# Two stacked attention layers: the other half's sums as plain fp32 matmuls in two 64-partition halves of a bank

### What is the reference?

```python
# layer 0
xf = x.reshape(b, c, n)                                  # 4 x 256 x 4096
q = jnp.einsum('dc,bcn->bdn', q_weight, xf)              # d = 32
k = jnp.einsum('dc,bcn->bdn', k_weight, xf)
v = jnp.einsum('oc,bcn->bon', v_weight, xf)
attn = softmax(jnp.einsum('bdi,bdj->bij', q, k), axis=-1)
x = gamma[0] * jnp.einsum('bcj,bij->bci', v, attn) + x
# layer 1
f = jnp.einsum('bcn,oc->bon', xf, wf) + bf[:, None]      # 32 rows each
g = jnp.einsum('bcn,oc->bon', xf, wg) + bg[:, None]
h = jnp.einsum('bcn,oc->bon', xf, wh) + bh[:, None]
attn = softmax(jnp.einsum('bcq,bck->bqk', f, g), axis=-1)
x0 = jnp.einsum('bck,bqk->bcq', h, attn)
v = jnp.einsum('bcn,oc->bon', x0, wv) + bv[:, None]
x = v * gamma[0] + x
```

### What does the change do?

The other half's tiles are no longer split. `u_st` holds u once, in fp32, with 64 columns. The sums of two neighbouring key tiles are made together, when the odd one is there: the even tile's plain fp32 matmul writes partitions 0 to 63 of the bank `acc`, the odd tile's partitions 64 to 127. `take_sums` and `fold` add the halves as before. The splits of the own tiles stay as they were; `e_t` and `p_lo` have eight buffers in place of six, `p_hi` six that only own tiles take. A ring buffer waits by `SUMMED`, which counts a pair of the other half as one.

```diff
-RING = 6
+RING, HRING = 8, 6
...
+def order_of_sums():
+
+    done, count = {}, 0
+    for t, (unit, j) in enumerate(TILES):
+        if unit < NOWN:
+            count += 1
+            done[t] = count
+        elif j % 2:
+            count += 1
+            done[t] = done[SLOT[unit, j - 1]] = count
+    return done
...
-HI, LO = zip(*(WAYS[way] for way in SPLITS))
+HI, LO = zip(*(WAYS[way if unit < NOWN else "w"] for way, (unit, j) in zip(SPLITS, TILES)))
...
-        u_st = sb("u_st", [P, KT, P], F32R)
+        u_st = sb("u_st", [P, KT, 2 * D])
...
-        p_hi = sb("p_hi", [P, RING, QB], F32R)
+        p_hi = sb("p_hi", [P, HRING, QB], F32R)
...
                 else:
-                    if j == 0 and unit > NOWN:
+                    if j % 2 == 0:
+                        return
+                    eng.wait_ge(exp_ok, t + 1)
+                    if j == 1 and unit > NOWN:
                         eng.wait_ge(gsum_ok, 2 * (unit - NOWN) - 1)
-                    if HI[t] == "whole":
-                        mm = eng.matmul(acc[:, 0, :], u_st[:, j, :].bitcast(F32), e_t[:, t % RING, :],
-                                        start=(j == 0), stop=(j == KT - 1))
-                    else:
-                        eng.matmul(acc[:, 0, :], u_st[:, j, :], hi, start=(j == 0), stop=False)
-                        mm = eng.matmul(acc[:, 0, :], u_st[:, j, :], lo, start=False, stop=(j == KT - 1))
+                    for half in range(2):
+                        key = j - 1 + half
+                        mm = eng.matmul(acc[half * 2 * D:(half + 1) * 2 * D, 0, :], u_st[:, key, :],
+                                        e_t[:, SLOT[unit, key] % RING, :], start=(key < 2), stop=(key >= KT - 2))
                 mm.then_inc(pv_done, 1)
...
                 if t >= RING:
-                    eng.wait_ge(pv_done, t - RING + 1)
+                    eng.wait_ge(pv_done, SUMMED[t - RING])
...
                 if HI[t] == "act":
+                    if OWN_NTH[t] >= HRING:
+                        eng.wait_ge(pv_done, SUMMED[OWN_TILES[OWN_NTH[t] - HRING]])
                     eng.wait_ge(exp_ok, t + 1)
...
-            def split_u(m):
-                for half in range(2):
-                    n = ARRIVAL[2 * m + half]
-                    tiles = slice(n * SUB, (n + 1) * SUB)
-                    eng.wait_ge(u_hi, 2 * m + 2)
-                    eng.tensor_tensor(u_st[:, tiles, 2 * D:4 * D],
-                                      acc_own[:, m % 2, half * C:(half + 1) * C].rearrange("p (t d) -> p t d", t=SUB),
-                                      u_st[:, tiles, 0:2 * D].bitcast(F32), ALU.subtract).then_inc(u_ok, 1)
```

More of the change, by code:

```diff
@@ L73 @@
 SLOT = {tile: t for t, tile in enumerate(TILES)}
+def order_of_sums():
[8 more added lines that the diff above has]
+    return done
+SUMMED = order_of_sums()
+OWN_TILES = [t for t, (unit, j) in enumerate(TILES) if unit < NOWN]
+OWN_NTH = {t: o for o, t in enumerate(OWN_TILES)}
 def kind_of(unit):
@@ L321, in build @@
         qk_psum, qk_hi, qk_lo = sem("qk_psum"), sem("qk_hi"), sem("qk_lo")
-        u_psum, u_hi, u_ok = sem("u_psum"), sem("u_hi"), sem("u_ok")
+        u_psum, u_ok = sem("u_psum"), sem("u_ok")
         xt_hi_ok, xt_ok = sem("xt_hi_ok"), sem("xt_ok")
@@ L421, in _ @@
                     eng.wait_ge(hi_ok[HI[t]], nth(HI, HI[t], t))
-                    eng.tensor_tensor(p_lo[:, t % RING, :], e_t[:, t % RING, :], p_hi[:, t % RING, :].bitcast(F32),
-                                      ALU.subtract).then_inc(lo_ok["pool"], 1)
+                    eng.tensor_tensor(p_lo[:, t % RING, :], e_t[:, t % RING, :],
+                                      p_hi[:, OWN_NTH[t] % HRING, :].bitcast(F32), ALU.subtract).then_inc(lo_ok["pool"], 1)
             for w in range(NOWN * NW):
@@ L513, in sums @@
                 unit, j = TILES[t]
-                hi, lo = p_hi[:, t % RING, :], p_lo[:, t % RING, :]
-                if HI[t] == "whole":
-                    eng.wait_ge(exp_ok, t + 1)
-                else:
+                if unit < NOWN:
+                    hi, lo = p_hi[:, OWN_NTH[t] % HRING, :], p_lo[:, t % RING, :]
                     eng.wait_ge(lo_ok[LO[t]], nth(LO, LO[t], t))
-                if unit < NOWN:
                     if t == 0:
@@ L739, in stack_hi, with keep_u @@
                     eng.activation(to[0:D, at(n)], st[r * D:(r + 1) * D, i % 2, :], ACT.Copy).then_inc(qk_hi, 1)
-            def split_u(m):
+            def keep_u(m):
                 eng.wait_ge(u_psum, m + 1)
@@ L744, in split_u @@
                     n = ARRIVAL[2 * m + half]
-                    eng.activation(u_st[:, n * SUB:(n + 1) * SUB, 0:2 * D],
-                                   acc_own[:, m % 2, half * C:(half + 1) * C], ACT.Copy).then_inc(u_hi, 1)
+                    eng.activation(u_st[:, n * SUB:(n + 1) * SUB, :],
+                                   acc_own[:, m % 2, half * C:(half + 1) * C], ACT.Copy).then_inc(u_ok, 1)
             def rowsum(k):
@@ L789, in hi @@
                 if HI[t] == "act":
+                    if OWN_NTH[t] >= HRING:
+                        eng.wait_ge(pv_done, SUMMED[OWN_TILES[OWN_NTH[t] - HRING]])
                     eng.wait_ge(exp_ok, t + 1)
-                    eng.activation(p_hi[:, t % RING, :], e_t[:, t % RING, :], ACT.Copy).then_inc(hi_ok["act"], 1)
+                    eng.activation(p_hi[:, OWN_NTH[t] % HRING, :], e_t[:, t % RING, :], ACT.Copy)\
+                       .then_inc(hi_ok["act"], 1)
             def stack1_hi(unit):
@@ L852, in _ @@
                 if i in (2, 4):
-                    split_u(i // 2 - 1)
+                    keep_u(i // 2 - 1)
             weights(0)
             put_max(0)
-            split_u(2)
+            keep_u(2)
             for t in range(AHEAD):
@@ L859, in _ @@
                 if t == 1:
-                    split_u(3)
+                    keep_u(3)
                 if t >= AHEAD - SPLIT_AHEAD:
@@ L951, in split @@
                 if HI[t] == "dve":
+                    if OWN_NTH[t] >= HRING:
+                        eng.wait_ge(pv_done, SUMMED[OWN_TILES[OWN_NTH[t] - HRING]])
                     eng.wait_ge(exp_ok, t + 1)
-                    single_port_copy(p_hi[:, slot, :], e_t[:, slot, :]).then_inc(hi_ok["dve"], 1)
+                    single_port_copy(p_hi[:, OWN_NTH[t] % HRING, :], e_t[:, slot, :]).then_inc(hi_ok["dve"], 1)
                 if LO[t] == "dve":
                     eng.wait_ge(hi_ok[HI[t]], nth(HI, HI[t], t))
-                    eng.tensor_tensor(p_lo[:, slot, :], e_t[:, slot, :], p_hi[:, slot, :].bitcast(F32),
+                    eng.tensor_tensor(p_lo[:, slot, :], e_t[:, slot, :], p_hi[:, OWN_NTH[t] % HRING, :].bitcast(F32),
                                       ALU.subtract).then_inc(lo_ok["dve"], 1)
@@ L968, in take_sums @@
                         else:
-                            eng.wait_ge(pv_done, SLOT[unit, KT - 1] + 1)
+                            eng.wait_ge(pv_done, SUMMED[SLOT[unit, KT - 1]])
                         eng.tensor_tensor(y[:, c, :], acc_own[:, c, :], r_all[:, 0, :], ALU.mult).then_inc(y_ok, 1)
                 else:
-                    eng.wait_ge(pv_done, SLOT[unit, KT - 1] + 1)
+                    eng.wait_ge(pv_done, SUMMED[SLOT[unit, KT - 1]])
                     eng.wait_ge(v_psum, CT * (idx + 1))
@@ L1066, in _ @@
                     stack_lo(i + 2)
-                if i in (2, 4):
-                    split_u(i // 2 - 1)
             maximum(0)
-            split_u(2)
             eng.wait_ge(w_in, 16 * W_LOADS)
@@ L1075, in _ @@
             for t in range(AHEAD):
-                if t == 1:
-                    split_u(3)
                 if t < SPLIT_AHEAD:
```

### What does the profiler show before the change?

How to read it: one execution, slowest core, us unless ns; L and a number is a source line. 1 busy time by engine, 2 the same in 40 slices (tenths; PEclk the granted TensorE clock), 3 DMA queues, 4 the chain that set the end, 5 groups by cost and what they waited for, 6 DMA issues and landing times.

```text
span 669.4 us, 7625 instructions; the slowest of 8 cores (662.0 to 669.4 us)
## 1 busy us (share of the span) xinstructions
PE 612.5 (91%) x2447; PEld 431.2 (64%) x2447; DVE 506.6 (76%) x790; ACT 514.3 (77%) x1081; POOL 448.9 (67%) x318
## 2 busy tenths in 40 slices
PE   6998888999998999998999998999988988959996
PEld 3566666767776777776767775777655655536553
DVE  1897788898878779687788786477588896897644
ACT  1687887999888998888989888667688874656761
POOL 2900786777366877784978765666778797795681
PEclk9985898999998999998999999899999997989999
DMA  8900000000000000000000000000000000000001
GB/s 224 316 13 0 1 0 1 0 1 1 0 1 0 0 1 1 0 1 0 2 0 1 0 1 0 1 0 1 1 0 0 1 0 1 32 1 0 32 16 47
DMA packets 4999, 11.78 MB, mean 18 GB/s; under 512 B 800, under 2 KB 1120, under 8 KB 4448
## 3 DMA queue, kind: packets, MB, share of 16 engines
q1 hardware_dynamic: 4960, 11.31, 5.3%
HBM read 9.21 MB, written 2.10 MB: 17 GB/s over the span
## 4 chain that ended last, share of the span: by engine, by line
PE 69%; DVE 20%; ACT 6%; issue 3%; DMA 1%; SPq 0%; ACTq 0%
PE mx L480 11%; PE acc_own L528 8%; DVE negmax L914 8%; PE acc_own L529 8%; PE st L508 8%; PE acc_own L530 8%; PE acc L543 4%; PE acc L544 4%; PE acc L620 3%; PE acc L621 2%; ACT mx L752 2%; DVE p_hi L947 2%; DVE l_inv L1029 2%; PE aux L552 2%; PE st L594 1%
## 5 line engine op out<-in xcount | busy, mean ns | idle before, releaser
L422 POOL TENSOR_TENSOR p_lo<-e_t,p_hi 128x512 fp32r<-128x512 f32 x227 | 290.0, 1295 | 160.9 <-DVE p_hi L947 81.4
L914 DVE TENSOR_REDUCE negmax<-mx 128x1 f32<-128x512 f32 x368 | 249.5, 687 | 107.6 <-PE mx L480 106.5
L752 ACT ACTIVATE mx<-mx,negmax 128x512 f32<-128x512 f32 x240 | 159.6, 665 | 51.1 <-DVE negmax L914 47.7
L786 ACT ACTIVATE e_t<-st 128x512 f32<-128x512 f32 x256 | 152.9, 598 | 24.0 <-PE st L508 23.3
L480 PE MATMUL mx<-k_stack,q_stack 96*128 96x512 f32 x368 | 153.8, 427 | 15.0 <-ACT mx L752 13.1
L428 POOL TENSOR_TENSOR p_lo<-e,p_hi 128x1024 fp32r<-128x1024 f32 x51 | 120.9, 2401 | 30.9 <-DVE p_hi L947 17.2
L528 PE MATMUL acc_own<-p_hi,xt_hi 128*128 128x512 f32 x256 | 109.5, 428 | 1.0 <-DVE y L970 1.0
L508 PE MATMUL st<-q_stack,k_stack 98*128 98x512 f32 x256 | 106.0, 416 | 3.8 <-ACT e_t L786 3.6
L947 DVE TENSOR_REDUCE p_hi<-e_t 128x512 fp32r<-128x512 f32 x159 | 107.3, 676 | 2.1 <-ACT e_t L786 2.1
L480 PEld LDWEIGHTS mx<-k_stack,q_stack 96*128 96x128 f32 x368 | 71.3, 194 | 55.8 <-ACT mx L752 27.7
L529 PE MATMUL acc_own<-p_hi,xt_lo 128*128 128x512 f32 x256 | 103.0, 402 | 0.0
(11 more groups left out here) (132 smaller groups left out, 763.0 us busy)
## 6 DMA issues: line engine op xcount, KB each, us to landing
xt_raw<-in_xt SPq DMA_DIRECT2D x4, 1024.0 KB, 15.0
x_own<-in_x SPq DMA_DIRECT2D x4, 512.0 KB, 13.3
x_oth<-in_x SPq DMA_DIRECT2D x4, 512.0 KB, 15.7
out<-y SPq DMA_DIRECT2D x8, 256.0 KB, 2.4
w_vn_sb<-in_w_vn SPq DMA_DIRECT2D x1, 256.0 KB, 5.4
w_v_sb<-in_w_v SPq DMA_DIRECT2D x1, 256.0 KB, 10.7
w_all_sb<-in_w_all SPq DMA_DIRECT2D x1, 128.0 KB, 2.6
w_fgh_sb<-in_w_fgh SPq DMA_DIRECT2D x1, 96.0 KB, 8.3
```

Of the source, the lines that this page charges most:

```text
L422: eng.tensor_tensor(p_lo[:, t % RING, :], e_t[:, t % RING, :], p_hi[:, t % RING, :].bitcast(F32), ALU.subtract).then_inc(lo_ok["pool"], 1)
L752: eng.activation(row_bank(k), row_bank(k), ACT.Exp, bias=negmax[:, kind, s, c:c + 1], accum_out=lpart[:, kind, s, c:c + 1]).then_inc(rowsu ...
L786: eng.activation(e_t[:, t % RING, :], st[:, t % 2, :], ACT.Exp).then_inc(exp_ok, 1)
L914: eng.tensor_reduce(negmax[:, maxima_of(unit), s, c:c + 1], row_bank(k), AX.X, ALU.max, negate=True)\
```

### How fast was the old version?

| | before |
|---|---|
| time, median of 3 runs | 679.57 us (670.33 to 705.7) |
| span of the profiled execution, slowest core (core 7) | 669.4 us |
| spans of the 8 cores | 662.0 to 669.4 us |
| TensorE (PE) busy | 612.5 us (91%) |
| VectorE (DVE) busy | 506.6 us (76%) |
| ScalarE (ACT) busy | 514.3 us (77%) |
| GpSimd (POOL) busy | 448.9 us (67%) |
| mean granted clock of TensorE, core 7 | 0.957 |

### Faster or slower?

Change in run time: +2.4%.

| | before | after |
|---|---|---|
| time, median | 675.33 us (670.33 to 705.7, 4 runs) | 688.81 us (686.47 to 712.29, 4 runs) |
| ratio | | 1.0243, 95% interval 1.0184 to 1.0302 |
| span, slowest core | 669.4 us | 684.7 us |
| mean of the 8 cores' spans | 665.8 us | 681.3 us |
| from the first own sum to the last sum of the other half, mean of the cores | 438.2 us | 453.9 us |

The ratio, and what is said of single runs further down, leave out executions in which one die ran at a lower clock, so the ratio is not the quotient of the two medians. The change made the kernel slower by 2.4%; the interval reaches down to 1.8%, so that it is slower is certain, and that it is slower by over 2% is only likely. All of it lies in the stage that the change touches: 453.9 - 438.2 = 15.7 us.

A forecast was written before the change was run, and what follows sets the result against it. The prediction took TensorE as the bound: from about 672 us, +20 for the pairs' three passes and -8 given back by lighter engines and the longer ring made 684 us, range 655 to 714.

The forecast's parts named there:

- TensorE is the bound of this stage: From about 125 to 507 us, TensorE was taken as the bound, busy 58.57 of 60 us.
- An unsplit fp32 matmul is two passes of 0.43 us on TensorE: In the sums on TensorE, a plain fp32 matmul was put at about 0.85 us, two passes of 0.43.
- The pair costs three passes, 1.28 us, 0.32 more than the split tiles: In the other half's sums, one pass of each tile overlaps: +0.32 us a pair, +20 us over 63 pairs.
- The strongest way to the other side: Halves overlap fully, TensorE saves 6 us, waits and queues some 10: about 656 us; faster by over 2% had 0.22.
- The lighter engines and the longer ring give back 8 us: Over the stage, less work on GpSimd, VectorE and ScalarE plus the longer ring recover TensorE's idle time: 8 us.

### Why was the prediction right, and where it was not?

The prediction said 684 us, in a range of 655 to 714, and slower as the likeliest outcome. Measured were 688.81 us and a ratio of 1.0243 (1.0184 to 1.0302). The direction and the size were right; the way to them was right in part only, and that the sum came out near is in part luck, as two errors in the price of a pair nearly cancel.

**TensorE is the bound of this stage: right.** With the splits of the other half's tiles taken out alone, and TensorE's matmuls left as many (and as long but for two tiles, worth 0.8 us), the kernel took 666.65 us against 670.79, a ratio of 0.9947. GpSimd's busy time fell from 448.9 to 305.8 us for it, and VectorE's from 506.6 to 441.0.

**An unsplit fp32 matmul is two passes of 0.43 us on TensorE: right.** With 128-column fp32 matmuls in place of the 64-column ones, so that nothing overlaps, a pair of key tiles cost TensorE 1.72 us, four times 0.43.

**The pair costs three passes, 1.28 us, 0.32 more than the split tiles: this step failed, in both of its parts.** It assumed that only the even tile's second pass and the odd tile's first one run together, and 0.96 us for the split tiles, which measure 0.94. The trace shows full overlap: of the four matmul records of a pair two start 0.007 us apart and two more 0.48 us later. With both matmuls sent to the same 64 partitions the pair went from 1.21 to 2.06 us and the kernel from 688.81 to 733.63 us, so the overlap is worth 0.85 us a pair. And it had no fixed cost. With it a pair is 0.86 us of passes plus 0.35 us for the change from 128-column to 64-column matmuls and back: 1.21 us. The two errors, -0.43 and +0.35, nearly cancel, which is why +20 us was forecast where the pairs cost +16.

The fixed cost could have been read before the change ran. In the first 45 us of the kernel before stand blocks of four fp32 matmuls, some of 64 columns and some of 128, with the same matmuls behind them (core 0):

```profile
35.05 1.93 PE L448 MATMUL st<-x_own,w_all_sb 128*64 128x512 f32 x4
36.91 0.72 PE L480 MATMUL mx<-k_stack,q_stack 96*128 96x512 f32 x2
```

```profile
40.46 1.94 PE L448 MATMUL st<-x_oth,w_all_sb 128*128 128x512 f32 x4
41.83 1.02 PE L480 MATMUL mx<-k_stack,q_stack 96*128 96x512 f32 x2
```

From the block's start to the end of the two matmuls behind it, the one of 64 columns takes 36.91 + 0.72 - 35.05 = 2.58 us and the one of 128 takes 2.39: 0.19 us more, as much as the pair pays behind itself. The blocks that ran at full clock on the other cores show the same starts. A short block of 32 rows, in the midst of the stage (core 7), has the edges on both sides, 0.33 us ahead and 0.34 behind, where 0.24 is usual:

```profile
226.96 0.40 PE L508 MATMUL st<-q_stack,k_stack 98*128 98x512 f32 x1
227.29 0.43 PE L577 MATMUL aux<-ident,h_rows 32*128 32x32 f32 x4
227.66 0.50 PE L528 MATMUL acc_own<-p_hi,xt_hi 128*128 128x512 f32 x1
228.00 0.39 PE L529 MATMUL acc_own<-p_hi,xt_lo 128*128 128x512 f32 x1
```

**The main cause of the slowdown is that fixed cost.** TensorE takes 0.35 us to go from 128-column to 64-column matmuls and back, once for every pair of tiles. Without it a pair would cost 0.86 us, less than the 0.94 us of the split tiles. It is shown twice: with 128-column matmuls in the same places the next weight load runs ahead again and the cost over the passes is zero; with four tiles in a group a group costs 2.06 us, 4 x 0.43 + 0.35, where two pairs cost 2.41, and the ratio to the kernel before falls from 1.0243 to 1.0175. 64 changes there and back at 0.35 us are 22 us.

**The strongest way to the other side, full overlap and 656 us: its condition came true and its time did not.** The price on TensorE was forecast from passes alone (-6 us), and going to 64 columns and back turned it into +16.

**The lighter engines and the longer ring give back 8 us: mis-sized.** With the splits taken out alone the cores' mean span went from 665.8 to 661.8 us. Of these 4.0 us 0.8 are the two tiles that were unsplit before, which leaves 3.2 for the lighter engines. What the ring brings by itself was not run. In the changed kernel the account is: 16.3 for the pairs, less 3.2, is 13.1; the cores' mean span grew by 681.3 - 665.8 = 15.5 us, so 2.4 us are left over. Counted in the stage alone it is 16.3 less 5.3 against 15.7, and 4.7 us are left over. They can be found among TensorE's waits: its late starts outside the pairs hold 31.9 us in place of 27.2, those of the row maxima's matmuls 20.5 in place of 15.0, and ScalarE's results for these are awaited 17 times in place of 8 on the two profiled cores. That the burst of sums causes them fits, but it was only argued.

### What carries over to other kernels?

Two 64-column matmuls into different halves of a bank do run side by side, fp32 as well (two passes start 0.007 us apart), but here TensorE paid 0.35 us each time it went to them and back; so count these changes before you count the passes. Longer groups save changes (0.35 us for each pair that joins another), but of the 11 us that groups of four tiles saved in this way only 4 arrived. Price both against what is replaced: here one fp32r pass took 0.235 us and an fp32 matmul two passes of 0.43, so even a perfect overlap could save only 0.08 us a pair, less than one change costs (0.35). And where TensorE is the bound, work taken from other engines is worth little: a third of GpSimd's and an eighth of VectorE's gave 4 us of 671 here. A kernel may already hold some matmuls of the shape that you want to bring in: look at the starts around them first. Here they showed 0.19 us of the 0.35 before the change was made.

### What did the runs show of the hardware that was not expected?

- The four passes of two fp32 matmuls in different halves start two by two, 0.007 us apart within a couple and 0.48 us from one to the next, although the even tile's matmul stands first in the program. With both matmuls in one half all four passes follow one another (0.48, 0.43 and 0.43 us apart), so each couple holds one pass of either tile.
- Going to 64 columns and back costs 0.35 us in all: 0.33 us in place of 0.24 ahead of the first pass, 0.48 in place of 0.43 between the first two, 0.52 in place of 0.43 ahead of the next wide matmul, and 0.34 in place of 0.24 behind that one. Matmuls of 65 and 96 columns among those of 128 cost nothing: their starts stay 0.23 to 0.24 us apart.
- A pass of 64 columns alone takes 0.43 us, as one of 128 does: half the columns save nothing without the overlap.
